# Releasing gather buffers in parts in two stages, and moving one load of node numbers to another stage

### Which function is being tuned?

```python
# first network
h = gelu(x @ W_in + b_in)
h = layer_norm(gelu(gat(h, src_sl, dst_sl, W1, ...)))      # two attention layers
h = layer_norm(gelu(gat(h, src_sl, dst_sl, W2, ...)))
h, _ = scan(rk4_step, h, None, length=4)                   # integration: tanh(y @ Wa + bo1) @ Wb + bo2
for _ in range(3):                                         # three hops
    cur = segment_sum(cur[src], dst) / deg[:, None]
    hops.append(cur)
attn = softmax(stack(hops) @ w_hop); x = x + (sum(attn * hops)) @ W_out + b_out
# second network, on h = relu(layernorm(x))
comp = h[src] * rel_emb[rel_id]
score = sum(comp * h[dst])
alpha = segment_softmax(score, dst)
x = x + tanh(batch_norm(segment_sum(comp * alpha, dst) @ neigh_w))
```

### What was edited?

The load of `nid` goes from the spreading stage to the start of the integration stage, where it follows the first loads of the state. That stage waits for it at its end. In the third hop GpSimd begins the gathers of a round after six of the twelve sums that read the same buffer, and waits for all of them before its seventh gather; VectorE counts up one more semaphore in each round for this. In the relation stage GpSimd waits before every fourth gather for the piece that read those four columns, in place of all three pieces before the first.

```diff
 def spread_ed(nc, t, d, r, layer):
                 sp.dma_start(r["ed"][:, :, :], v[:, :, C + H:GW]).then_inc(own_in, 16)
-                sp.dma_start(r["nid"][:, :], v[:, :, GW + 1].bitcast(I32)).then_inc(src_in, 16)
-                sp.wait_ge(src_in, 16)
+                sp.wait_ge(own_in, 16)
...
+def window_nodes(te):
+    return te[0:EP, :].rearrange("(p j) c -> p j c", p=128)[:, :, GW + 1].bitcast(I32)
...
 def ode_nodes(nc, t, d, r):
             for s in range(OSL):
                 load_y0(0, s)
+            sp.dma_start(r["nid"][:, :], window_nodes(t["te"])).then_inc(nid_in, 16)
             body(0)
...
                 sp.wait_ge(stored[s], (OIT - (s == OSL - 1)) * 16)
+            sp.wait_ge(nid_in, 16)
...
 def hop_nodes(nc, t, d, r):
             for i in range(IT):
-                if i > 1:
-                    pool.wait_ge(sums_ready, i - 1)
-                pace.tick()
-                gather_window(nc, rows[i % 2], t["p2"], r["src_at"], i, rows_in[i % 2])
+                for a in range(W):
+                    if i > 1 and a == 0:
+                        pool.wait_ge(half_ready, i - 1)
+                    if i > 1 and a == W // 2:
+                        pool.wait_ge(sums_ready, i - 1)
+                    if a == 0:
+                        pace.tick()
+                    nc.gpsimd.indirect_dma_start(out=rows[i % 2][:, a, :], ...).then_inc(rows_in[i % 2], 16)
...
                     if a < W - 1:
                         st.link(ins)
+                        if a == W // 2 - 1:
+                            dve.sem_inc(half_ready, 1)
...
 def relation_edges(nc, t, d, r):
             for i in range(IT):
-                if i > 1:
-                    pool.wait_ge(comp_ready, (i - 1) * SL)
-                pace.tick()
                 for a in range(W):
+                    if i > 1 and a % A == 0:
+                        pool.wait_ge(comp_ready, (i - 2) * SL + a // A + 1)
+                    if a == 0:
+                        pace.tick()
                     nc.gpsimd.indirect_dma_start(out=hs[i % 2][:, a, :], ...).then_inc(rows_in[i % 2], 16)
```

More of the change, by code:

```diff
@@ L1003, in spread_ed @@
         own_in = ph.sem("own_in")
-        src_in = ph.sem("src_in")
         tail_in = ph.sem("tail_in")
@@ L1822, in ode_nodes @@
         fix_stored = ph.sem("fix_stored")
+        nid_in = ph.sem("nid_in")
         y0 = ph.sbs("y0", [128, G], n=OSL)
@@ L2268, in hop_nodes @@
         start = ph.sem("start")
+        half_ready = ph.sem("half_ready")
         sums_ready = ph.sem("sums_ready")
@@ L2366, in _ @@
             for i in range(IT):
-                if i > 1:
-                    pool.wait_ge(sums_ready, i - 1)
-                pace.tick()
-                gather_window(nc, rows[i % 2], t["p2"], r["src_at"], i, rows_in[i % 2])
+                for a in range(W):
[5 more added lines that the diff above has]
+                        pace.tick()
+                    nc.gpsimd.indirect_dma_start(out=rows[i % 2][:, a, :], out_offset=None, in_=t["p2"][0:EP, :],
+                                                 in_offset=at(r["src_at"][:, i * W + a:i * W + a + 1])).then_inc(rows_in[i % 2], 16)
         @block.vector
```

### Where does the old version spend its time?

How to read it: one execution, slowest core, us unless ns; L and a number is a source line. 1 busy time by engine, 2 the same in 40 slices (tenths; PEclk the granted TensorE clock), 3 DMA queues, 4 the chain that set the end, 5 groups by cost and what they waited for, 6 DMA issues and landing times. The chain is left out here.

```text
span 7150.2 us, 85389 instructions
## 1 busy us (share of the span) xinstructions
PE 4140.3 (58%) x18399; PEld 2834.7 (40%) x18399; DVE 5057.9 (71%) x13980; ACT 3674.8 (51%) x7763; POOL 4441.9 (62%) x4034
## 2 busy tenths in 40 slices
PE   2365268867997889888898840000005554655554
PEld 1143157766886334344343320000004544555332
DVE  5776278868996888888888855545547885887332
ACT  0255145644553666666666644434436665665222
POOL 0177578847884554555555557767767665764677
PEclk9677678877776999999999975555557776777767
DMA  0277865535553000001000026656657884554444
GB/s 8 74 215 211 111 159 179 183 114 155 176 179 121 29 24 30 29 25 34 24 28 31 24 75 194 195 165 203 201 185 259 277 275 157 188 186 140 155 151 132
DMA packets 592074, 947.30 MB, mean 132 GB/s; under 512 B 182168, under 2 KB 386720, under 8 KB 591952
## 3 DMA queue, kind: packets, MB, share of 16 engines
q1 hardware_dynamic: 482144, 700.59, 31.5%
q0 software_dynamic: 109808, 245.44, 12.1%
HBM read 488.06 MB, written 457.66 MB: 132 GB/s over the span
## 5 line engine op out<-in xcount | busy, mean ns | idle before, releaser
L2040 ACT ACTIVATE od_t<-od_z,r_tanh_bias 128x512 f32<-128x512 f32 x1200 | 849.7, 720 | 584.5 <-DVE od_z L1931 551.3
L1983 PE MATMUL od_pz<-od_t,r_WbWa 128*128 128x512 f32 x2400 | 1085.4, 593 | 1.5 <-ACT od_z L2030 1.5
L1910 POOL TENSOR_TENSOR od_tt<-od_t 128x512 f32<-128x512 f32 x400 | 528.8, 1322 | 633.4 <-ACT od_t L2040 633.3
L1983 PEld LDWEIGHTS od_pz<-od_t,r_WbWa 128*128 128x128 f32 x2400 | 455.2, 190 | 579.4 <-issue 534.6
L2209 PE MATMUL hf_pc<-r_tail,r_carry 128*128 128x129 f32 x4 | 1.5, 488 | 1118.8 <-PEq L94 1118.8
L2163 DVE SCALAR_TENSOR_TENSOR h_sums<-h_sums,r_same,h_rows 128x129 f32<-128x129 f32 x792 | 280.8, 355 | 497.1 <-issue 217.5
L1931 DVE SCALAR_TENSOR_TENSOR od_z<-od_pz,od_zs 128x512 f32<-128x512 f32 x900 | 603.8, 682 | 37.4 <-PE od_pz L1983 37.4
L1906 POOL TENSOR_TENSOR od_ut<-od_u,od_t 128x512 f32<-128x512 f32 x300 | 461.6, 1546 | 255.1 <-ACT od_t L2040 246.8
L1082 POOL DMA_INDIRECT ga_rows<-w_g,r_src x396 | 410.2, 1036 | 179.4 <-issue 117.0
L1082 POOL DMA_INDIRECT ga_rows<-w_g,r_src_at x396 | 420.5, 1062 | 124.3 <-issue 116.6
L1082 POOL DMA_INDIRECT hn_rows<-w_p,r_src_at x396 | 394.9, 997 | 158.4 <-issue 112.5
(11 more groups left out here) (637 smaller groups left out, 12661.6 us busy)
## 6 DMA issues: line engine op xcount, KB each, us to landing
w_state<-ga_state SPq DMA_DIRECT2D x66, 884.0 KB, 3.7
w_agg<-h_agg SPq DMA_DIRECT2D x66, 780.0 KB, 7.4
w_p<-h_mean SPq DMA_DIRECT2D x66, 774.0 KB
w_g<-ni_row SPq DMA_DIRECT2D x396, 68.5 KB
w_g<-ga_g SPq DMA_DIRECT2D x33, 816.0 KB
ga_own<-w_te SPq DMA_DIRECT2D x33, 792.0 KB
ga_own<-w_g SPq DMA_DIRECT2D x33, 792.0 KB
h_own<-w_agg SPq DMA_DIRECT2D x33, 780.0 KB
```

The source lines that it names most:

```text
L1910: nc.gpsimd.tensor_tensor(out=tt[s][:, :], in0=tk[1][s][:, :], in1=tk[2][s][:, :], op=ALU.add).then_inc(tt_ready[s], 1)
L1983: nc.tensor.matmul(pz[s][:, :], r[w][:, :], src[s][:, :], start=True, stop=True).then_inc(mm_done[s], 1)
L2040: nc.scalar.activation(tk[k][s][:, :], (zs if k == 0 else z)[s][:, :], ACT.Tanh, bias=r["tanh_bias"][:, b:b + 1]).then_inc(t_ready[s], 1)
```

### How long did it take before?

| | |
|---|---|
| median of three runs | 7145.38 us (7140.15 to 7145.87) |
| the profiled execution | 7151.88 us, span 7150.2 us |
| VectorE busy | 5057.9 us, 71% of the span |
| GpSimd busy | 4441.9 us, 62% |
| TensorE busy, ScalarE busy | 4140.3 us (58%), 3674.8 us (51%) |
| third hop, gathers of the 33 rounds issued | 5334.3 to 5883.3 us |
| relation stage, gathers issued | 5964.3 to 6548.4 us |
| node numbers, issue of the load | at 841.7 us, 29.6 us long |

### What was expected?

It took the spreading stage to be bound by the node-number load, and the third hop's rounds by VectorE, with nothing gained in the relation stage: 7145.4 - 24.4 + 2.7 = 7123.7 us, range 7112 to 7133 us.

### Faster or slower?

The edit hardly moved the run time (-0.31%).

The changed kernel takes 7116.43 us (median of 8 runs, 7115.18 to 7124.27) against 7141.53 us for the kernel before in the same comparison (8 runs, 7133.15 to 7146.79). The medians lie 25.1 us apart; the ratio over all runs is 0.9969 with a 95% interval of 0.9958 to 0.9979, which is 22 us faster, between 15 and 30 us.

A forecast was written before the change was run, and what follows sets the result against it.

The forecast's parts named there:

- The spreading stage would end just after VectorE's scans, 24.4 us earlier: Spreading stage: VectorE idles 24.9 us until the node numbers land; without that load 0.5 stays for the barrier, 24.4 us go.
- The load would be hidden in the integration stage: Integration stage: next state wanted a turn later, queues nearly empty, numbers read only in the last stage; no cost.
- In the third hop the earlier gathers would bring nothing, since VectorE sets the round: Third hop: GpSimd waits 34.2 us in 400 for sums, VectorE only 3.0 us for rows; earlier gathers end nothing sooner.
- VectorE's additional semaphore step would cost 2.7 us: Third hop, VectorE's path: one step a round; 33 waits of 0.16 us would be 5.3 us, half taken as estimate.
- In the relation stage nothing would change: Relation stage: GpSimd waits 45.5 us for products, VectorE's waits are on its own sums, not gathers; gain 0.
- The strongest way to the other side: Hop rounds: gathers beside the last six sums lengthen them 0.15 us each, 30 us over 33 rounds; total 7154 us.

### Why was the prediction right?

The prediction was 7123.7 us from 7145.4 us, 21.7 us less; measured were 22 us less (15 to 30 us). The mechanism held as well as the number, though with an interval 15 us wide the agreement to less than 1 us is luck. The main cause of the gain is that the spreading stage no longer waits for the node numbers: its stretch fell from 63.8 to 39.6 us, and with that move alone the kernel was 28 us faster (18 to 38 us).

- *The spreading stage would end just after VectorE's scans, 24.4 us earlier.* Right: 24.2 us. The composition differs a little. The idle time left ahead of the attention stage was 1.65 us, not the 0.5 us allowed for; in exchange the attention terms arrived sooner, 868.97 - 836.76 = 32.2 us after their issue instead of 33.2 us.
- *The load would be hidden in the integration stage.* Right. It takes 34.2 us there and draws out the issue of the next turn's states to 29.7 us, but from its first load to the next stage the integration took 1890.2 us with it (1890.3 us with the load moved alone), and 1891.6 to 1895.1 us in the four kernels that load the node numbers elsewhere. The place matters and not only the missing wait: with the load left in the spreading stage and its wait taken away, the kernel gained 18 us (10 to 25 us), because the attention stage's first rows then stood behind the node numbers and were used 69.9 us after the stage's first load instead of 56.8 us. The intervals of these gains (10 to 25 us, and 18 to 38 us for the move) overlap; in the traces the kernel without the wait is 8 us behind the changed one by the attention stage's last write of the attention terms (700.3 us for 692.4 us after the same load).
- *In the third hop the earlier gathers would bring nothing, since VectorE sets the round.* Right. With only half of the gathers issued, GpSimd waited for sums for 225.3 us of 400 and the hop went from 564.6 to 561.7 us between its first gather and its last sum. With the changed gather loops alone the kernel took 1.0002 of the time before (0.9992 to 1.0012).
- *VectorE's additional semaphore step would cost 2.7 us,* half of what one of VectorE's waits on its own sums would cost in each round, a guess. Right in size, as far as traces show it: the seventh sum starts 0.25 us after the end of the sixth where 0.16 us stands ahead of the second, the twelve sums of a round take 5.97 us for 5.85 us, and 33 rounds of that are 4 us. The stretch from the hop's first gather to the relation stage's first was 634.3 us in the mean of the two kernels with the step and 631.0 us in the mean of the four without. The measured times cannot resolve it: with the gather loops changed alone they allow anything from 6 us gained to 9 us lost. Whether a small part of it comes from something other than the step was not tried apart.
- *In the relation stage nothing would change.* Right: 603.5 us before, 603.1 us after, and 603.9 us with half of the gathers.
- *The strongest way to the other side, gathers that lengthen the sums they now run beside,* did not come about: those sums still start 0.50 us apart. Its premise was not new either: twelve sums took 5.85 us in a round of the kernel before in which gathers for the other buffer were issued all along, and 5.85 us in the kernel with half of the gathers, in a round where none was.

On the price of the load, the Trainium skill's page DMA: Bandwidth & Descriptors says in Rules for kernel authors that a strided or non-contiguous last dimension "Lowers to one descriptor per element". The trace agrees: in the kernel before, from the landing of the attention terms to the attention stage (874.2 to 905 us), the queue carried 47,077 packets of 0.19 MB together, about 4 bytes each, one word. As an estimate from the trace, 50,688 words over the core's 16 DMA engines are 3168 for each, and with the 34.2 us that the load took in the integration stage that is 10.8 ns for one.

The same page of the Trainium skill says in Queues, rings and completion order that on each DMA engine the descriptors of a queue are consumed in ring order. The trace with the load left in place and its wait taken away agrees: the node numbers landed 65.7 us after their issue, at 905.3 us, and VectorE used the first row loads issued behind them at 908.8 us.

### What carries over to other kernels?

Look for a load whose data is wanted much later than the barrier that waits for it: the idle time between the last instruction of the stage and the first of the next, with that load the last thing to land, is the gain, and it can be read off before anything is built. Moving such a load to a stage that moves little (24 to 34 GB/s in the profile's slices of the integration) shortened its old stage by 24 us here; leaving it in place and dropping only the wait gained 18 us, since the next stage's loads stood behind it. And a producer that waits for its consumer in most rounds has time to spare, as GpSimd did here: giving it buffers back sooner brought nothing, and the signal for it cost VectorE about 0.1 us a round.

### What did the runs show that was not expected?

- At these sizes the load's time goes by the number of its pieces, not by its bytes. The attention terms (792.0 KB, four words of each of 50,688 rows) were first used 32.2 us after their issue in the changed kernel, where nothing followed them on the queue; the node numbers (198.0 KB, one word of each row) landed 34.2 us after theirs, and 33.0 us in the kernel with the load moved alone.
- GpSimd's idle time did not become free time when its gathers began earlier. In 400 us of the third hop its wait for sums fell from 34.2 to 27.8 us, but its busy time rose from 284.8 to 291.6 us, for 285 and 284 instructions. These are two gathers of one round in the changed kernel's timeline of GpSimd:

```profile
5475.67 1.80 POOL L2381 DMA_INDIRECT hn_rows<-w_p,r_src_at  x1 [0.30 <-issue]
5477.77 0.95 POOL L2381 DMA_INDIRECT hn_rows<-w_p,r_src_at  x1 [0.30 <-issue]
```

  The usual gather takes 0.95 us; the fifth of this round took 1.80 us, while VectorE was ending twelve mixing operations without a wait between them (5473.41 to 5476.64 us). Whether these are its cause was not tried.
